# Splitting the 65-column fp32 matmuls of a linear-attention kernel into two halves of 64 weight columns

### What does this kernel compute?

```python
xn = _layernorm(x)                                   # x: (1, 2048, 128)
q, k, v = heads(xn @ Wq), heads(xn @ Wk), heads(xn @ Wv)      # 16 heads of 64
qp = exp(q @ W_feat - 0.5 * sum(q * q)) / sqrt(128)           # 128 features; kp likewise from k
# causal linear attention, for each head, over t:
S = S + k_t v_t^T;  z = z + k_t
num = q_t S;  den = q_t . z + EPS;  y_t = num / den
s = y @ Wo
# mixture of 8 experts, 2 for each token, and a shared one, on xn
g = silu(shared(xn) + sum_e w_e * expert_e(xn))
out = x + s * g
```

### What was edited?

A helper issues two matmuls in place of one: the first takes weight columns 0 to 63 and writes output partitions 0 to 63, the second takes columns 64 to 127 and writes partitions 64 to 127, with the same moving operand. It is used for the three products with 65 moving columns. The semaphore is raised by the last of the halves.

```diff
+        HALVES = (slice(0, P // 2), slice(P // 2, P))
...
+            def mm_halves(dst, cols, weights, moving, start, stop):
+
+                for half in HALVES:
+                    last = nc.tensor.matmul(dst[half, cols], weights[:, half], moving, start=start, stop=stop,
+                                            skip_group_check=True)
+                return last
...
                     for h in range(HG):
-                        nc.tensor.matmul(OUT[:, h * EV:(h + 1) * EV], phi[:, u, 0, h, c * P:(c + 1) * P],
-                                         state[:, i % 2, h, :], start=(h == 0), stop=False, skip_group_check=True)
+                        mm_halves(OUT, slice(h * EV, (h + 1) * EV), phi[:, u, 0, h, c * P:(c + 1) * P],
+                                  state[:, i % 2, h, :], start=(h == 0), stop=False)
...
                     for h in range(HG):
-                        last = nc.tensor.matmul(OUT[:, h * EV:(h + 1) * EV], probs[:, h, :], v1[:, u, c, h, :],
-                                                start=(i == 0 and h == 0), stop=True, skip_group_check=True)
+                        last = mm_halves(OUT, slice(h * EV, (h + 1) * EV), probs[:, h, :], v1[:, u, c, h, :],
+                                         start=(i == 0 and h == 0), stop=True)
...
                     for h in range(HG):
-                        last = nc.tensor.matmul(STATE[:, h * EV:(h + 1) * EV], k_tok[:, h, :], v1[:, u, c, h, :],
-                                                start=True, stop=True)
+                        last = mm_halves(STATE, slice(h * EV, (h + 1) * EV), k_tok[:, h, :], v1[:, u, c, h, :],
+                                         start=True, stop=True)
```

### What does the profiler show before the change?

One profiled execution on the slowest core, in us unless ns is written; L12 is line 12 of the kernel. 1 busy time (PEld: TensorE's weight loads), 2 busy tenths in 40 slices (PEclk: granted clock), 3 DMA queues, 4 the chain that ended last, 5 costly groups with the idle time before them and its releaser, 6 DMA issues.

```text
span 621.1 us, 12594 instructions
## 1 busy us (share of the span) xinstructions
PE 588.7 (95%) x4250; PEld 538.0 (87%) x4251; DVE 337.3 (54%) x848; ACT 453.7 (73%) x901; POOL 247.6 (40%) x231
## 2 busy tenths in 40 slices
PE   3999999999999999989999999799999999999996
PEld 2789899998878888869999999699999989898896
DVE  7856776554224555554455445344455445767754
ACT  4978778886526666668888888688888878877742
POOL 5246544667700000003433334233433335676654
PEclk9889999999999999999999999899999999999999
DMA  4107210002411122110000000000000000100102
GB/s 140 51 2 286 88 39 10 18 18 91 164 32 55 55 59 59 55 52 2 2 1 2 14 14 2 2 1 2 0 1 1 1 1 18 27 26 18 27 26 68
DMA packets 24587, 23.77 MB, mean 38 GB/s; under 512 B 3286, under 2 KB 20826, under 8 KB 24154
## 3 DMA queue, kind: packets, MB, share of 16 engines
q1 hardware_dynamic: 22490, 18.90, 9.6%
q0 software_dynamic: 2048, 4.20, 2.3%
HBM read 14.83 MB, written 8.26 MB: 37 GB/s over the span
## 4 chain that ended last, share of the span: by engine, by line
PE 80%; DVE 8%; ACT 7%; issue 2%; DMA 2%; POOL 1%; DVEq 0%; SPq 0%; ACTq 0%
PE bank L529 10%; PE bank L531 9%; PE bank L530 9%; PE bank L554 8%; PE bank L631 8%; PE bank L641 7%; PE bank L623 6%; PE bank L781 6%; PE bank L661 4%; PE bank L562 4%; PE bank L759 3%; PE bank L725 2%; DVE e_lo L1009 2%; ACT e_hi L855 2%; PE bank L653 2%
## 5 line engine op out<-in xcount | busy, mean ns | idle before, releaser
L446 POOL TENSOR_TENSOR e_lo<-e_b,e_hi 64x512 fp32r<-64x512 f32 x122 | 155.6, 1275 | 336.3 <-ACT e_hi L850 310.3
L1009 DVE TENSOR_TENSOR e_lo<-bank,e_hi 64x512 fp32r<-64x512 f32 x128 | 88.1, 688 | 28.4 <-ACT e_hi L855 27.3
L1023 DVE TENSOR_SCALAR den<-bank 128x4 f32<-128x4 f32 x64 | 10.4, 162 | 144.3 <-PE bank L631 144.3
L833 ACT ACTIVATE area<-bank 128x512 f32<-128x512 f32 x128 | 70.1, 596 | 7.1 <-PE bank L531 5.5
L554 PE MATMUL bank<-area 128*128 128x128 f32 x512 | 69.9, 280 | 4.9 <-issue 3.1
L631 PE MATMUL bank<-v,small 128*128 128x65 f32 x512 | 67.9, 276 | 4.1 <-DVE small L998 4.1
L855 ACT CAST e_hi<-bank 64x512 fp32r<-64x512 f32 x116 | 67.4, 581 | 2.1
L554 PEld LDWEIGHTS bank<-area 128*128 128x128 f32 x512 | 63.4, 195 | 5.6 <-issue 4.0
L631 PEld LDWEIGHTS bank<-v,small 128*128 128x128 f32 x512 | 62.5, 192 | 5.6 <-DVE small L998 5.1
L623 PEld LDWEIGHTS bank<-small,area 128*128 128x128 f32 x480 | 62.6, 191 | 5.1
L641 PEld LDWEIGHTS bank<-v,small 128*128 128x128 f32 x480 | 62.6, 191 | 4.9
(11 more groups left out here) (178 smaller groups left out, 1247.6 us busy)
## 6 DMA issues: line engine op xcount, KB each, us to landing
x_ring<-x_slots SPq DMA_DIRECT2D x39, 64.0 KB, 1.8
y_slots<-y_ring SPq DMA_DIRECT2D x39, 64.0 KB, 1.5
e_raw<-L_ffn_We SPq DMA_DIRECT2D x8, 256.0 KB, 3.8
x_slots<-be_bd SPq DMA_DIRECT2D x2, 1024.0 KB, 5.6
e_b<-L_ffn_be SPq DMA_DIRECT2D x1, 2048.0 KB, 9.2
x_sb<-L_attn_x SPq DMA_DIRECT2D x4, 256.0 KB, 4.4
out<-x_sb SPq DMA_DIRECT2D x3, 256.0 KB, 2.3
w_raw<-L_attn_Wq SPq DMA_DIRECT2D x4, 128.0 KB, 2.1
```

The lines of the kernel that those rows point to most:

```text
L446: return nc.gpsimd.tensor_tensor(stack_lo[rows, s, h, :], squares[rows, s, :], stack_hi[rows, s, h, :].bitcast(F32), ALU.subtract)
L833: nc.scalar.activation(phi[:, u, b // 2, b % 2 * 2 + h, :], FEAT[h][:, :], ACT.Exp).then_inc(phi_done, 1)
L1009: last = nc.vector.tensor_tensor(stack_lo[rows, s, h, :], proj_bank(i)[rows, :], stack_hi[rows, s, h, :].bitcast(F32), ALU.subtract)
```

### How fast was the old version?

| | |
|---|---|
| median of three runs | 623.0 us |
| span of the profiled execution | 621.1 us |
| TensorE matmuls busy | 588.7 us (95%), 4,250 passes |
| TensorE weight loads busy | 538.0 us (87%), 4,251 |
| ScalarE / VectorE / GpSimd busy | 453.7 (73%) / 337.3 (54%) / 247.6 us (40%) |
| mean granted TensorE clock | 0.990 |
| share of TensorE in the chain that ended last | 80% |

### What was predicted before the run?

The prediction took TensorE to bound the kernel where the change acts. From 623 us it took off 52 us for shorter passes and added 18 us for changes of width, giving 589 us, between 562 and 658.

### Faster or slower?

New time over old: 0.9729, so faster.

The kernel takes 604.89 us after the change (median; 604.53 to 605.89) against 622.81 us before, a ratio of 0.9729 over the single runs (95% interval 0.9707 to 0.9751; the two medians alone give 0.9712): faster by 18 us, about half of the 34 us that were forecast, and inside the range of 562 to 658 us.

What follows compares the result with a forecast made beforehand.

Steps and rivals of the forecast that it cites:

- two halves on different columns of the array overlap: Changed matmuls on TensorE: two half passes run partly at the same time, taking 0.07 us where a full pass takes 0.105.
- The saving: Three changed matmul groups in the attention loop: 1,472 passes, each 0.035 us shorter as two halves, 52 us in all.
- the switches: TensorE going from full to half width and back, about four times a step, some 250 times: 18 us at 0.07 each.
- the sum: Whole kernel: 623 us less 52 us saved plus 18 us for changes of width, giving 589 us.
- ScalarE's 1.21 us of room in a step does not bind: Attention step: ScalarE busy 5.91 of 7.12 us, so its room was said to cover the 0.8 us saved per step.
- The other side of the forecast: Changed matmuls: halves do not overlap, 0.06 us each, adding 22 us plus 18 us: 663 us; slower by over 0.2% had 0.35.

### Why was the prediction right in direction and twice too large?

**The main cause of the gain, as forecast: two halves on different columns of the array overlap.** TensorE bounds most steps, and what sets a full-width fp32 pass there is its weights: passes with 8, 65 and 128 moving columns all came 0.105 to 0.113 us apart. With halves alternating, half passes come 0.031 us apart on average, two of them in 0.062 against the 0.105 of one full pass; the forecast took 0.07. In the single records a pair takes about 0.058 us, as much as one half pass takes next to another on the same columns (0.055 to 0.061), so the overlap is almost complete. With the same matmuls ordered so that neighbours use the same half, they come 0.050 us apart on average, and the kernel takes 623.58 us, 0.4% more than before the change (a ratio of 1.0038). So the overlap is the whole gain of 18 us. The Trainium skill, page "TensorEngine Tiling (Array Packing)", section "Key Properties", states that different tiles can load weights and multiply in parallel; these two runs agree. A weight load fell from 0.192 us for 128 columns to 0.137 for 64. The Trainium skill, page "TensorE: Matmul & The Clock Gate", section "LDWEIGHTS (loading the stationary operand)", has a load's time go with its columns, 1.2 of them in a nanosecond, an estimate of 0.053 us for the 64 columns saved; the 0.055 us measured agrees, while the whole loads took 0.085 us more than the estimates of 0.107 and 0.053 us for 128 and 64 columns.

**The saving and the switches: both larger than the sum had them, which cancelled.** The forecast saved 52 us, with 0.07 us for two half passes, and allowed 18 us for going from full to half width and back. Before the change the 24 full passes of a step, up to the start of the next other matmul, took 2.55 us (1.71 for the two products that follow each other, 0.84 for the third). 24 pairs at 0.058 us are 1.39 us, which is an estimated saving of 1.16 us a step, 74 us over the loop's 64 steps. The three products took 1.69 us (1.08 and 0.61), the first half pass came 0.09 us later than a full pass would, twice a step, and where nothing else held TensorE a step fell from 7.12 to 6.53 us: 0.59 us was left, 38 us over 64 steps. So the switches cost an estimated 0.57 us a step, 36 us, twice what was allowed. Both terms were some 20 us too small, and that their difference, 34 us, came near the 38 us that TensorE offered is luck. The Trainium skill, page "TensorEngine Tiling (Array Packing)", section "Key Properties", says that a change of tiling mode drains the array, and the first half pass, 0.09 us late, agrees.

**Why only half of it arrived.** At 0.59 us in each of the 64 steps the change was worth 37.8 us; between the two profiles the loop's end came 18.4 us earlier. Of the 19.4 us missing, 8.3 were lost in the last 15 steps, 4.7 in eight steps that open a block of four chunks, 3.0 in the first steps of the three later groups and 2.9 in six steps of the first group; the rest is spread over the others. (Steps are numbered from 0 over all four groups.)

**The step that failed: "ScalarE's 1.21 us of room in a step does not bind".** The forecast read it from busy times of one step, 5.91 of 7.12 us, and put the cost of waiting for ScalarE at nothing. But in every fourth step the scores wait for the last exponential of four chunks, and that comes at the end of a chain through ScalarE (squares, casts, casts, exponentials). Before the change these exponentials ended 0.1 us ahead of the scores: no room, whatever the busy share was. After it, TensorE came early and lost the 0.6 us that it had gained, and eight such steps took 7.17 or 7.18 us in both kernels. With two casts of 0.58 us moved from ScalarE's chain to VectorE, they fell to 6.53 or 6.54 us (one, in the first group, to 6.97) and the kernel took 601.71 us, and the same move in the kernel before took its block-opening steps from 7.17 to 7.12 us and that kernel to 627.46. These eight steps are 4.7 us of the missing gain. The first steps of the later groups open a block too. In that of the last group the output matmul of the step before waited for ScalarE's copy, which stands behind the same casts and exponentials: before, after, and with the casts moved,

```profile
508.27 0.71 PE L661 MATMUL bank<-wo,small 128*128 x4 [1.21 <-ACT small L866]
```

```profile
490.64 0.71 PE L669 MATMUL bank<-wo,small 128*128 x4 [1.73 <-ACT small L874]
```

```profile
486.19 0.71 PE L669 MATMUL bank<-wo,small 128*128 x4 [0.79 <-ACT small L869]
```

and the step took 7.26, 7.71 and 6.76 us. The first steps of the second and third group did not fall so when the casts were moved (129.2 to 129.6 and 13.05 to 12.8 us).

**What the sum left out: the last steps belong to the gathers.** The forecast counted 64 steps alike and so put the gathers' share at nothing; that step failed too. In the last 15, GpSimd and VectorE gather and add up the experts' rows; GpSimd stands for the landing of a gather and only then computes what TensorE needs next. These steps took 102.2 us before and 101.6 after, although TensorE's busy time in them had fallen from 98.5 to 91.3 us: 8.3 us of gain lost, the largest single part. With the gathers and the waits on them left out of both kernels, the same steps took 97.6 and 89.8 us, and the kernels 617.45 and 590.98 us, 26.5 us apart instead of 17.9.

**What stays open.** Six steps of the first group, where VectorE also ranks the tokens for the experts, gained 0.6 us instead of 3.5. The traces show TensorE waiting there for VectorE's mask, in steps 3 to 9 before and after (us in total, times, longest):

```profile
PE bank L631 <- DVE small L998: 0.8, 1, 0.8
```

```profile
PE bank L538 <- DVE small L1006: 3.1, 5, 1.6
```

That is 2.3 of the 2.9 us; no run took that wait away. The first step of the third group became 1.0 us longer, and the rows show TensorE's clock in it. It stood idle for 3.1 us ahead of that step's scores before the change and for 3.0 us after, for nothing that the profile shows, and ran on at a lower granted clock: on average over the step 0.86 before, 0.74 after, and 0.86 in the kernel after without the gathers, which does the same work in this step (start and end, length; busy us and instructions of PE, PEld, DVE, ACT, POOL; clock, DMA share, GB/s):

```profile
386.83:398.85 12.02, 7.74 (x43) 6.91 (x43) 3.42 (x9) 6.21 (x12) 2.04 (x2) 0.86 0.01 3
```

```profile
374.50:387.55 13.05, 8.32 (x51) 6.93 (x52) 3.41 (x8) 6.78 (x13) 2.54 (x2) 0.74 0.01 4
```

```profile
374.04:386.44 12.40, 7.76 (x51) 6.55 (x52) 3.41 (x8) 6.60 (x13) 2.54 (x2) 0.86 0.01 4
```

So about 0.65 us of the 1.0 goes with the clock. Why it stayed low for longer in one of the two is not shown, nor why the second group's first step, which holds the experts' part, gained only 0.2 us.

**The other side of the forecast**, 663 us if halves do not overlap, did not come, since the halves do overlap. With a product's halves in a row the kernel takes 623.58 us: on the same columns half passes came 0.055 to 0.061 us apart, close to the 0.06 taken, but upper halves still ran beside lower ones at the seams, which brought the average down to 0.050, and the steps that wait for ScalarE lost nothing.

### What carries over to other kernels?

In this kernel the fp32 matmuls with few moving columns are held by their weights: passes with 8, 65 and 128 moving columns came equally far apart. Splitting the weight columns in two and alternating the halves let TensorE run them side by side (604.89 us against 622.81), but the split alone gains nothing: with the halves in a row instead, the kernel took 623.58 us. Price a change of width from rows of its own: here it took back half of what the overlap saved. Before multiplying a gain per step by the number of steps, sort the steps by what ends last in each: a consumer that needs the newest result only every fourth step shows no wait, and has no slack either. The place to read slack is the distance between the producer's end and the consumer's start in that step, not the busy share.

### What did the hardware show that was not expected?

Half passes of one product and of the next, on different halves of the array, overlap across the loops: in the run with the halves ordered one after the other, records of the second product's lower halves stand among those of the first product's upper halves, at 441.26 and 441.32 us within 0.01 us of each other, and each of the two comes again some 0.06 us later, the distance that it has alone.

A faster TensorE that then waits can lose its clock. In one of the last steps of the kernel after, it stood 3.38 us for VectorE's mask, which stood behind a gather, and the clock was granted at 0.61 on average in the next three microseconds, that is, part of that time at the lower of its two levels, 1.2 instead of 2.4 GHz; in the three microseconds before, TensorE had been busy for 0.52 us (windows of the kernel after, columns as in the last rows):

```profile
584.00:587.00 3.00, 0.52 (x16) 0.52 (x18) 2.19 (x3) 0.00 (x0) 2.61 (x2) 1.00 0.00 0
587.00:590.00 3.00, 3.00 (x33) 2.93 (x30) 1.39 (x5) 0.79 (x2) 0.03 (x1) 0.61 0.29 87
```

Over the steps from 49 to 63 the granted clock was 0.98, where it was 1.00 before the change and also in the kernel after with the gathers left out.
